# Routed-expert stage of an attention + MoE block: order of the token list, the weight scales and the weight reloads

### Which function is being tuned?

```python
def _L0_ffn_ref(x, gate_w, w1, w2):
    probs = jax.nn.softmax(x @ gate_w, axis=-1)
    topw, topi = jax.lax.top_k(probs, 2)
    topw = topw / topw.sum(axis=-1, keepdims=True)
    combine = (jax.nn.one_hot(topi, E, dtype=x.dtype) * topw[..., None]).sum(axis=-2)
    def body(acc, params):
        w1_i, w2_i, cw = params
        h = jax.nn.gelu(x @ w1_i, approximate=False)
        return (acc + cw[..., None] * (h @ w2_i), None)
...
x = x + _L0_xattn_ref(_layernorm(x, axis=-1), ctx_1024, ctx_1024, Wq, Wk, Wv, Wo)
x = x + _L0_ffn_ref(_layernorm(x, axis=-1), gate_w, w1, w2)
```

### What was edited?

In the routing block VectorE no longer waits for the weight maximum (`e_gmax`), and no longer computes the weight scales, the combine coefficients and the unit map; right after the column maxima (`w_norm`) it reads the list matmul and makes the token list, and the block ends. All that was left out there is done at the start of VectorE's part of the expert block, with a new semaphore chain `mchain`; the 8 high conversions of rank 0 by ScalarE move there as well, after `scaled`. TensorE waits for the unit map (`tmap_set`) before it loads the expert registers. The reload of rank r (2 and up) now also waits until TensorE has transposed 8(r - 2) + 2 units, where before the reloads followed each other without a pause. `pow2_scales`, `weights_hi`, `weights_lo` and `load_rank` are as they were.

```diff
--- before.py
+++ after.py
@@ -1205,24 +1205,6 @@
                 dve.wait_ge(squared, 2 * NX)
                 nc.vector.tensor_reduce(absmax[:, W1:W2 + 1], norms.rearrange("p (m n) -> p m n", m=2), AX.X, ALU.max)\
                     .then_inc(w_norm, 1)
-                dve.wait_ge(e_gmax, 1)
-                g_bits = gmax[:, W1:W2 + 1].bitcast(I32)
-                link(nc.vector.tensor_scalar(g_bits, g_bits, 0x7F800000, 1, ALU.bitwise_and, ALU.logical_shift_right))
-                link(nc.vector.tensor_scalar(g_bits, g_bits, float(127 << 22), None, ALU.add))
-                wlink = pow2_scales(dve, W1, W2 + 1, echain, None)
-                dve.sem_inc(scaled, 1)
-                nc.vector.tensor_scalar(s_pre[:, :], pw[:, W1:W1 + 1], 2.0 ** -25, None, ALU.mult)
-                nc.vector.tensor_scalar(s_hid[:, :], sc[:, W1:W1 + 1], 2.0 ** -8, None, ALU.mult)
-                wlink(nc.vector.tensor_tensor(s_out[:, :], pw[:, W1:W1 + 1], pw[:, W2:W2 + 1], ALU.mult))
-                wlink(nc.vector.tensor_scalar(s_out[:, :], s_out[:, :], 2.0 ** -20, None, ALU.mult))
-                for k in range(2):
-                    nc.vector.tensor_scalar(coef[:, :, k], ew[:, k, :], s_out[:, :], None, ALU.mult)
-
-                link(nc.vector.tensor_tensor(cmp_, end_unit.unsqueeze(1).broadcast_to([P, NT, NX]),
-                                             iotile.unsqueeze(2).broadcast_to([P, NT, NX]), ALU.is_le))
-                link(nc.vector.tensor_reduce(et, cmp_, AX.X, ALU.add))
-                link(nc.vector.tensor_scalar(tmap[0:1, 0:NT], et[0:1, :], float(NX - 1), float(EXPERT_BYTES), ALU.min, ALU.mult))
-
                 dve.wait_ge(list_mm, B)
                 link(nc.vector.tensor_scalar(bits, psb[2][:, 0:NT].bitcast(I32), 14, None, ALU.logical_shift_right))
                 nc.vector.tensor_scalar(high, bits, MARK, None, ALU.bitwise_and)
@@ -1243,10 +1225,6 @@
                     for m in range(2):
                         w = WSF[:, (2 * e + m) * CH:(2 * e + m + 1) * CH]
                         nc.scalar.activation(w, w, ACT.Square, accum_out=norms[:, m * NX + e:m * NX + e + 1]).then_inc(squared, 1)
-                act.wait_ge(scaled, 1)
-                for k in range(CHUNKS):
-                    weights_hi(act, 0, k)
-
             @block.gpsimd
             def _(pool):
                 pool.wait_ge(w_norm, 1)
@@ -1287,9 +1265,9 @@
         aux_at[0] = 0
         xg = [beside(2 * E, F16) for _ in range(XG)]
         ysb = [beside(E, F32) for _ in range(YB)]
-        (g0, g1, g2, g3, t_T, t_cp, h_mm, gel_done, h_hi, h_split, y_mm, y_cp, sc0, sc1, sc2, sc3) = sems(
+        (g0, g1, g2, g3, t_T, t_cp, h_mm, gel_done, h_hi, h_split, y_mm, y_cp, sc0, sc1, sc2, sc3, mchain, tmap_set) = sems(
             "g0", "g1", "g2", "g3", "t_T", "t_cp", "h_mm", "gel_done", "h_hi", "h_split", "y_mm", "y_cp",
-            "sc0", "sc1", "sc2", "sc3")
+            "sc0", "sc1", "sc2", "sc3", "mchain", "tmap_set")
         gsem, ssem = [g0, g1, g2, g3], [sc0, sc1, sc2, sc3]
         W2_AT = EC * 2 * PIECE
         FH = PIECE // E
@@ -1338,6 +1316,7 @@
             @block.sync
             def _(sp):
                 for rank in range(2, NX):
+                    sp.wait_ge(t_T, TP * (rank - 2) + 2)
                     load_rank(sp, rank)
                 sp.wait_ge(w_in, 32 * NX)
 
@@ -1445,6 +1424,7 @@
                     if real(tile):
                         hidden(tile, now)
 
+                pe.wait_ge(tmap_set, 1)
                 first = [None, None] + experts("first", 0, PEEL)
                 for o in range(PEEL):
                     body(Tile(0, o), first)
@@ -1473,6 +1453,9 @@
                         nc.scalar.activation(gel[:, q], psb[tile.par * NQ + q][:, :], ACT.Gelu, bias=zero1[:, :],
                                              scale=s_pre[:, :]).then_inc(gel_done, 1)
 
+                act.wait_ge(scaled, 1)
+                for k in range(CHUNKS):
+                    weights_hi(act, 0, k)
                 tiles(act, body)
 
             @block.vector
@@ -1499,6 +1482,32 @@
                             dve.wait_ge(h_hi, tile.t * NQ + (q + 1))
                             nc.vector.scalar_tensor_tensor(lo, gel[:, q], s_hid[:, :], hi, ALU.mult, ALU.subtract)\
                                 .then_inc(h_split, 1)
+
+                m = [0]
+
+                def mlink(ins):
+                    m[0] += 1
+                    ins.then_inc(mchain, 1)
+                    dve.wait_ge(mchain, m[0])
+
+                dve.wait_ge(e_gmax, 1)
+                g_bits = gmax[:, W1:W2 + 1].bitcast(I32)
+                mlink(nc.vector.tensor_scalar(g_bits, g_bits, 0x7F800000, 1, ALU.bitwise_and, ALU.logical_shift_right))
+                mlink(nc.vector.tensor_scalar(g_bits, g_bits, float(127 << 22), None, ALU.add))
+                wlink = pow2_scales(dve, W1, W2 + 1, echain, None)
+                dve.sem_inc(scaled, 1)
+                nc.vector.tensor_scalar(s_pre[:, :], pw[:, W1:W1 + 1], 2.0 ** -25, None, ALU.mult)
+                nc.vector.tensor_scalar(s_hid[:, :], sc[:, W1:W1 + 1], 2.0 ** -8, None, ALU.mult)
+                wlink(nc.vector.tensor_tensor(s_out[:, :], pw[:, W1:W1 + 1], pw[:, W2:W2 + 1], ALU.mult))
+                wlink(nc.vector.tensor_scalar(s_out[:, :], s_out[:, :], 2.0 ** -20, None, ALU.mult))
+                for k in range(2):
+                    nc.vector.tensor_scalar(coef[:, :, k], ew[:, k, :], s_out[:, :], None, ALU.mult)
+
+                mlink(nc.vector.tensor_tensor(cmp_, end_unit.unsqueeze(1).broadcast_to([P, NT, NX]),
+                                             iotile.unsqueeze(2).broadcast_to([P, NT, NX]), ALU.is_le))
+                mlink(nc.vector.tensor_reduce(et, cmp_, AX.X, ALU.add))
+                mlink(nc.vector.tensor_scalar(tmap[0:1, 0:NT], et[0:1, :], float(NX - 1), float(EXPERT_BYTES), ALU.min, ALU.mult))
+                dve.sem_inc(tmap_set, 1)
 
                 for k in range(CHUNKS):
                     weights_lo(dve, 0, k)
```

### Where does the old version spend its time?

The page is one execution under the profiler, slowest core; times in us unless marked ns, Lnnn a source line. Parts: engine busy times, 40 slices in busy tenths (PEclk is TensorE's granted clock), DMA queues, the critical chain, the costliest instruction groups (busy, mean ns, idle before and its releaser), DMA issues. The chain is left out here.

```text
span 921.6 us, 26904 instructions
## 1 busy us (share of the span) xinstructions
PE 714.5 (78%) x9768; PEld 621.6 (67%) x9769; DVE 602.9 (65%) x1635; ACT 489.1 (53%) x751; POOL 358.1 (39%) x325
## 2 busy tenths in 40 slices
PE   2488856889989983423299999999999999999920
PEld 2255535778777872421288989898989898989910
DVE  3666636778888996879665656565656565453548
ACT  1488836778888882669354434443534444333300
POOL 1222206778888893410223323333323333332200
PEclk8699987999999995555599999999999999999965
DMA  9344445778888860312777111111111111111059
GB/s 305 105 140 141 139 140 148 161 175 175 175 165 156 178 144 33 106 51 87 247 254 239 53 40 46 43 46 34 50 40 43 46 41 45 40 51 34 25 183 364
DMA packets 124576, 108.00 MB, mean 117 GB/s; under 512 B 57741, under 2 KB 112015, under 8 KB 124528
## 3 DMA queue, kind: packets, MB, share of 16 engines
q1 hardware_dynamic: 117712, 89.68, 35.5%
q0 software_dynamic: 6816, 17.71, 6.1%
HBM read 77.73 MB, written 30.54 MB: 117 GB/s over the span
## 5 line engine op out<-in xcount | busy, mean ns | idle before, releaser
L1473 ACT ACTIVATE phase_region<-bank,zero,s_pre 128x512 f32<-128x512 f32 x142 | 110.4, 777 | 224.6 <-PE bank L1407 224.6
L1407 PE MATMUL bank<-phase_region,expert_weights 128*128 128x128 f16 x3408 | 205.1, 220 | 2.1 <-ACT phase_region L1465 2.1
L1429 PE MATMUL bank<-expert_weights,phase_region 128*128 x1704 | 205.3, 279 | 0.2
L1407 PEld LDWEIGHTS bank<-phase_region,expert_weights 128*128 x3408 | 198.9, 98 | 4.5 <-issue 2.5
L1429 PEld LDWEIGHTS bank<-expert_weights,phase_region 128*128 128x128 f16 x1704 | 167.1, 100 | 23.4 <-issue 1.3
L1359 POOL DMA_INDIRECT expert_out<-beside_region,attn_weights x71 | 71.8, 1011 | 269.7 <-DVE beside_region L1484 253.4
L693 POOL TENSOR_TENSOR phase_region<-phase_region 128x1024 f16<-128x1024 f32 x64 | 136.4, 2132 | 37.1 <-ACT phase_region L812 35.5
L1498 DVE TENSOR_SCALAR phase_region<-phase_region,s_hid 128x512 f16<-128x512 f32 x142 | 69.2, 488 | 91.2 <-ACT phase_region L1473 90.9
L1500 DVE SCALAR_TENSOR_TENSOR phase_region<-phase_region,s_hid 128x512 f16<-128x512 f32 x142 | 106.7, 751 | 5.1
L735 DVE TENSOR_REDUCE bank<-bank 128x8 f32<-128x512 f32 x128 | 85.0, 667 | 27.8 <-ACT beside_region L806 17.6
L793 ACT ACTIVATE phase_region<-bank,pbias,s_attn 128x512 f32<-128x512 f32 x128 | 91.3, 758 | 5.9 <-PE bank L850 5.8
(11 more groups left out here) (184 smaller groups left out, 1052.7 us busy)
## 6 DMA issues: line engine op xcount, KB each, us to landing
expert_weights<-in_L_ffn_w_dram SPq DMA_DIRECT2D x32, 1024.0 KB, 6.3
qk_split<-beside_region SPq DMA_DIRECT2D x64, 128.0 KB
phase_region<-qk_split SPq DMA_DIRECT2D x64, 128.0 KB, 3.2
expert_weights<-expert_out SPq DMA_DIRECT2D x8, 1024.0 KB, 13.3
v_split<-beside_region SPq DMA_DIRECT2D x8, 544.0 KB, 3.2
beside_region<-v_split SPq DMA_DIRECT2D x64, 68.0 KB, 4.9
residual<-in_x_dram SPq DMA_DIRECT2D x4, 1024.0 KB, 11.7
expert_weights<-in_ctx_dram SPq DMA_DIRECT2D x4, 1024.0 KB, 11.9
```

The lines of the kernel that those rows point to most:

```text
L1407: last = nc.tensor.matmul(psb[tile.par * NQ + q][:, (f % SQ) * SLOTS:(f % SQ + 1) * SLOTS], w1_tile(e, a, c, f), xT[:, tile.par, 2 * s + c ...
L1429: last = nc.tensor.matmul(psb[4 + tile.par][:, 0:E], hid[:, tile.par, s, f, :], w2_tile(e, a, f), start=(n == 0), stop=(n == len(OUTPUT_TE ...
L1473: nc.scalar.activation(gel[:, q], psb[tile.par * NQ + q][:, :], ACT.Gelu, bias=zero1[:, :], scale=s_pre[:, :]).then_inc(gel_done, 1)
```

### How fast was the old version?

| what | value |
|---|---|
| device time, median of 3 runs | 923.95 us (921.69 to 925.06) |
| the profiled execution: its own time, and its span | 923.27 us, span 921.6 us |
| PE / DVE / ACT / POOL busy over the span | 78% / 65% / 53% / 39% |
| 436 to 449 us: PE busy, granted clock, DMA share, GB/s | 1.51 us of 13, 0.50, 0.50, 163 |
| 449 to 456 us | 0.69 us of 7, 0.50, 1.02, 371 |
| 456 to 464 us | 6.79 us of 8, 0.72, 0.79, 270 |
| 480 to 500 us | 18.21 us of 20, 1.00, 0.77, 253 |
| 550 to 650 us | 95.66 us of 100, 0.98, 0.14, 44 |
| last matmul of the experts | shortly before 886 us |
| first matmul of the first unit (L1407) | 455.92 us |

### What happened to the run time?

Faster: a run takes 0.7% less time than it did.

The changed kernel takes 917.12 us (median of 9 runs, 913.88 to 919.72), the kernel before 923.67 us (9 runs, 921.26 to 927.58): ratio 0.993, 95% interval 0.9911 to 0.9949, which is 6.5 us or 0.7% less. The profiled execution has a span of 916.1 us (before 921.6). TensorE's busy time is the same (713.9 us, before 714.5), so the time came out of a wait.

What follows compares the result with a forecast made beforehand. TensorE was taken to bound the expert stage (busy 95.66 of 100 us), so the gain is the first unit's earlier start: gather 4 us earlier, rows near 447.5, first hidden matmul 6.1 us earlier, giving 917.8 us, range 914.8 to 921.5.

Steps and rivals of the forecast that it cites:

- The barrier and the gather move 4 us earlier: End of routing block: without scale chain and unit map, list decode starts about 439.5; first gather moves from 447.01 to about 443.0.
- The rows should be there near 447.5: First gather: with rank 2's reload held until two units are transposed, rows land near 447.5; before, transposes started at 454.43.
- the step that credits the pacing with it: First gather: holding rank 2's reload was to end its late landing, 7.4 us to the transposes against a 2.9 us median.
- Then ScalarE, VectorE and the register load hold the start to 449.8: Expert block start: conversions to 448.4, low parts to 448.7, registers to 448.4; first hidden matmul near 449.8 instead of 455.92.
- The bound for the registers: TensorE loads registers only after the unit map, about 446; issue gaps up to 2.3 us bound that at 448.4.
- Nothing is given back in the first units: Expert stage: condition that the first unit's earlier start carries through whole as the change's gain; no loss was sized.
- The forecast's 6.1 us: First hidden matmul: starts near 449.8 instead of 455.92, 6.1 us earlier, taken as the gain.
- Paced reloads cost nothing: Expert loop: each paced reload starts five units (5.5 us each) before its first conversion, so should cost nothing.
- The rival that each reload in the loop costs 1.5 to 2 us: Expert loop: five reloads each delay gathers or instructions, eating the gain, about 926 us; chance of slower 0.05.
- The 1.8 us that TensorE idled from 480 to 500 us: Loop entry before the change: idle with reloads running, no more than later, cited as sign that paced reloads cost nothing.

### Why was the prediction right?

The prediction was 917.8 us, by the first hidden matmul starting 6.1 us earlier; measured were 917.12 against 923.67 us, ratio 0.993 (0.9911 to 0.9949). The main cause is that the first unit's rows reach TensorE earlier: measured from the start of the column maxima (L1206), which end the part that the change leaves alone, the first transposes moved from 15.31 to 7.96 us. TensorE works off the 71 units of the expert stage without slack, so the lead stays to the end: the third unit was 6.20 us earlier, the last 5.88. The cause is as forecast; two steps on the way to the number were not, and that the number came out so close is in part luck.

The 7.35 us have two parts. The gather is issued 4.24 us earlier, and its rows take 3.11 us less (4.31 us from issue to transposes, before 7.42). Of the 3.11 us, 0.49 are GpSimd's own issue of the gather, 1.30 us instead of 1.79, and 2.62 the wait behind it. The issue took 1.79 us in the two kernels in which VectorE's low parts had begun before it, and 1.30 in the others; why was not tested.

Point by point:

- *The barrier and the gather move 4 us earlier, because the scale chain and the map leave VectorE's path.* Right: 4.24 us. With the scale chain and the map put back at the end of the routing block, behind the list, and the reloads still paced, the gather was issued at 7.38 us again (before 7.89, changed 3.65), and the ratio was 0.9956, no different from what the paced reloads give by themselves (0.9947). So it is the block's barrier that had to move; being first inside the block is worth nothing. One detail was missing: before the change ScalarE, with its eight conversions until 445.90 us, reached the barrier after VectorE (445.35). The conversions had to move too. By themselves they were worth 0.31 us of the 0.51 between 7.89 and 7.38, and with them left ahead of the barrier the gather could not have moved by 4 us.
- *The rows should be there near 447.5, because rank 2's reload is held until two units are transposed.* The time is right (447.41) and the mechanism of the loss too: before, the reload was issued 0.26 us behind the gather and filled the DMA engines (share 0.99 to 1.04) until the rows were in. The kernel before with nothing but the paced reloads had its rows in 3.52 us instead of 7.42, and 0.9947 (0.9927 to 0.9967) of the time. But the step that credits the pacing with it in this kernel fails. The changed kernel without the pacing had 4.30 us and 0.9931 (0.9907 to 0.9956), no different from 4.31 us and 0.993 with it. `load_rank` waits until the rank before has landed; the gather now starts while rank 1's reload is still on its way, so rank 2's is issued only after the first rows are in (445.30 against 445.01). With that hold taken away as well the rows took 6.32 us. The earlier list and the pacing remove the same collision, and once the list is early the pacing has nothing left to remove. Alone they gave 6.64 and 4.64 us at the third unit, together 6.20, and not a sum; the 0.44 between 6.64 and 6.20 is the clock of the second unit (last section). The intervals of 0.993 and 0.9947 overlap, so that the new order is worth more than the line of pacing is read from the marks (third unit 1.56 us earlier) and not from the times.
- *Then ScalarE, VectorE and the register load hold the start to 449.8.* The first hidden matmul started at 449.12, released by VectorE's low parts. ScalarE's conversions and copy ended at 448.88, with it: with the combine coefficients moved behind the last unit, which brought the map and the low parts forward by 0.64 us, the first hidden matmul did not move (9.71 us behind the maxima's start, changed kernel 9.67) and was released by ScalarE's copy. The bound for the registers was too high: the transposes followed the end of the map by 1.42 us, and not by the 2.3 us taken from the loop's gaps; in the run with the map 0.64 us earlier they hardly moved (0.05 us), so the rows were the limit.
- *Nothing is given back in the first units.* This term was missing. The first hidden matmul was 7.13 us earlier, the second unit's 6.67, the third unit's transposes 6.20. The first 0.46 went to a chain: ScalarE's first conversion of rank 1 waited 2.39 us for VectorE's low parts of rank 0, so the GELU of the first unit and then the copy of the second came late, and TensorE waited 2.20 us for that copy (before 1.21), while the first unit's matmuls took 0.54 us less (4.43, before 4.97). The chain and not the matmuls sets that time: in the changed kernel without pacing they took 5.29 us, and the second unit's began at 16.56 us all the same (with pacing 16.53). The other 0.47 is the clock, as the last section shows. The forecast's 6.1 us was right by luck in this: an early start that was 1.0 us too small met a loss of 0.9 us that it did not count.
- *Paced reloads cost nothing.* Right: from 550 to 650 us TensorE was busy for 95.71 of 100 us with reloads running (DMA share 0.27) and 95.66 without (0.14), no conversion in the loop waited for a reload, and taking the pacing out left the ratio at 0.9931. The rival that each reload in the loop costs 1.5 to 2 us is refuted; the loop's eight issue gaps add up to 17.9 us in both kernels. The 1.8 us that TensorE idled from 480 to 500 us before, with reloads running, is the first of these gaps (1.79 us).

The Trainium skill, *DMA: Bandwidth & Descriptors*, "Queues, rings and completion order", says that each DMA engine goes round-robin between the queue rows that have work, a packet at a time. By this rule, a gather queued beside a bulk reload is stretched but does not wait for the reload's end; the run in which rank 2's reload did not wait for rank 1's agrees: the rows came in at 445.67 us, and the reloads kept the engines at a share of 1.01 to 1.09 until 449.

### What carries over to other kernels?

Look for what the first work of a stage waits for, and measure that wait from a mark that the change does not touch: here all of the gain, 6 us of 920, lay between the last shared event and the third unit, and the scatter of whole executions (5.8 us in the changed kernel) is nearly as large. When a change removes the same collision in two ways, test each alone before crediting either: here the line of pacing showed no gain beside the new order, and the one line alone gave 0.9947. Before work is moved off the way to a barrier, find every engine that reaches it within a microsecond of the last.

### What did the runs show of the hardware?

A small gather beside bulk loads: from the end of its issue to the first transposes it took 1.7 to 1.8 us with the DMA engines otherwise idle (two kernels), 2.9 to 3.0 us beside the last part of a 2 MB reload (three kernels), and 5.0 to 5.6 us with a whole reload queued at the same moment (two kernels).

TensorE's granted clock fell in a gap of 2.2 us. The windows of the changed kernel around the wait for the second unit's copy (stretch, busy us of PE, PEld, DVE, ACT and POOL, granted clock, DMA share, GB/s):

```profile
454.00:455.00 1.00, 0.00 (x0) 0.00 (x0) 0.27 (x1) 1.00 (x2) 0.00 (x0) 1.00 0.00 0
455.00:456.00 1.00, 0.02 (x1) 0.05 (x1) 0.96 (x3) 1.00 (x3) 0.00 (x0) 0.95 0.85 66
456.00:457.00 1.00, 1.00 (x10) 0.99 (x11) 0.96 (x2) 0.46 (x1) 0.00 (x0) 0.50 0.45 184
457.00:458.00 1.00, 1.00 (x12) 1.00 (x11) 0.85 (x2) 0.00 (x0) 0.00 (x0) 0.50 1.03 426
```

In the kernel before the same wait was 1.21 us; its hidden matmuls of the second unit:

```profile
462.32 3.95 PE L1407 MATMUL bank<-phase_region,expert_weights 128*128 128x128 f16 x48 [1.21 <-ACT phase_region L1465]
```

and its windows around that wait:

```profile
461.00:462.00 1.00, 0.11 (x3) 0.00 (x0) 0.26 (x1) 1.00 (x2) 0.00 (x0) 1.00 1.04 375
462.00:463.00 1.00, 0.68 (x9) 0.62 (x10) 0.96 (x3) 0.80 (x2) 0.00 (x0) 1.00 1.03 360
463.00:464.00 1.00, 1.00 (x16) 0.90 (x16) 0.67 (x2) 0.00 (x0) 0.00 (x0) 1.00 1.09 370
```

The clock had reached 1.00 (2.4 GHz) by 454 us, and it came back from the gap at 0.50 (1.2 GHz): the 48 hidden matmuls of the second unit took 4.42 us, against 3.95 in the kernel before. That is the 0.47 us given back. In the six other profiles the same gap was 1.00 to 1.21 us, and these matmuls took 3.91 to 3.95. The Trainium skill, *TensorE: Matmul & The Clock Gate*, "Part 1: The HAM clock gate", calls the half rate the array's default, from which activity releases it. The trace agrees: the changed kernel's granted clock was 0.50 from 446 to 449 us, with TensorE busy for 0.58 of 3 us, and 1.00 from 453 to 454, behind the first unit's matmuls.

The loop's eight issue gaps of about 2.1 us are followed by the same loss, but not each time: a unit takes 5.52 us from transposes to transposes, but the one behind a gap took 5.65 to 5.81 us three times and 7.2 to 7.6 us five times, in the kernel before and in the changed one alike, and in the kernel with pacing alone two and six times. In one such unit of 7.58 us in the changed kernel the granted clock was 0.50 (538 to 540 us); in one of 5.66 us in the kernel before it was 1.00 (496 to 498 us). What decides it was not tested; it is 1.5 to 2 us each time, and so a likely source of the scatter between executions.
